# Lanes swapped on VectorE, router heads as columns, weights over GpSimd's queue, expert quarters moved

## The edit

The projection with swapped lanes is no longer computed by TensorE: VectorE multiplies the one projection by the sines (with the sign on the source lane) and by the cosines, and swaps the neighbouring lanes of the first product with a shuffle; GpSimd's sum of the two waits for the shuffle. The router heads are computed with the router's weights as the stationary side, 32 columns of the array for each of the four tiles of 128 nodes, copied out by ScalarE and turned by one transpose, with an expert quarter between. ScalarE's root for the next block is issued before its quarters. The experts' weights and the blank rows are loaded over GpSimd's queue and no longer over SyncE's. The first three node steps with quarters take two in place of one, and the other constants move; the quarters left for the gap ahead of the window loop go from six to one. In the direct part ScalarE refills each bank with the bias two quarters later than before.

```diff
+SWAPPED = [i ^ 1 for i in range(32)]
 def rotated(what, hq, i):                                  # GpSimd
     pool.wait_ge(s_ring[slot(what, i)], drained(what, i))
+    pool.wait_ge(s_swap, at(8, 4 + 4 * (1 - hq) + i + 1))
 def rotate(what, hq, i):                                   # VectorE
-    dve.tensor_tensor(t1[:, :], bank[:, 0, :], c, ALU.mult)
-    dve.tensor_tensor(t2[:, :], bank[:, 1, :], s, ALU.mult).then_inc(s_ring[slot(what, i)], 1)
+    dve.tensor_tensor(t2[:, :], bank[:, 0, :], s, ALU.mult).then_inc(s_mid, 1)
+    dve.wait_ge(s_mid, at(8, done + 1))
+    dve.tensor_tensor(t1[:, :], bank[:, 0, :], c, ALU.mult).then_inc(s_ring[slot(what, i)], 1)
+    dve.stream_shuffle(t2[:, :], t2[:, :], SWAPPED).then_inc(s_swap, 1)
 def project(what, hq, i):                                  # TensorE
-    for s in range(2):
-        for k in range(KK):
-            ins = pe.matmul(ps[slot(what, i)][:, s, :], wt[:, 2 * (i // 2) + s, k, P * hq:P * hq + P],
-                            xnT[:, k, HALF * (i % 2):HALF * (i % 2) + HALF], start=(k == 0), stop=(k == KK - 1))
+    for k in range(KK):
+        ins = pe.matmul(ps[slot(what, i)][:, 0, :], wt[:, i // 2, k, P * hq:P * hq + P],
+                        xnT[:, k, HALF * (i % 2):HALF * (i % 2) + HALF], start=(k == 0), stop=(k == KK - 1))
...
-PRE_NODES = (0, 0, 0, 1, 1, 1, 2, 2, 2, 2, 2, 2, 2, 2, 2, 2)
+PRE_NODES = (0, 0, 0, 2, 2, 2, 2, 2, 2, 2, 2, 2, 2, 2, 2, 2)
-PRE_LISTS = 33
-PRE_LATE = 10
-PRE_OPEN = 5
-PRE_UNIT = 13
+PRE_LISTS = 34
+PRE_LATE = 9
+PRE_OPEN = 8
+PRE_UNIT = 12
...
 # SyncE, before its loads of node blocks 2 to 15
-sp.dma_start(w1[:, :, :, :], w["w1"]).then_inc(s_w, 16)
-sp.dma_start(w2[:, :, :, :], w["w2"]).then_inc(s_w, 16)
-sp.wait_ge(s_mem, 1)
-sp.dma_start(found[P * JT:P * JT + 1, :], none[:, :]).then_inc(s_none, 16)
-for k in range(SPOTS):
-    sp.dma_start(spots_v[k], blanks).then_inc(s_blanks, 16)
 # GpSimd
+pool.dma_start(w1[:, :, :, :], w["w1"]).then_inc(s_w, 16)
+pool.dma_start(w2[:, :, :, :], w["w2"]).then_inc(s_w, 16)
+pool.wait_ge(s_mem, 1)
+pool.dma_start(found[P * JT:P * JT + 1, :], none[:, :]).then_inc(s_none, 16)
 for b in range(NBLK):
     ...
+    if b % 4 == 3:
+        pool.dma_start(spots_v[b // 4], blanks).then_inc(s_blanks, 16)
 # TensorE
 def heads(b):
-    for t in range(MTT):
-        for c in range(KK):
-            ins = pe.matmul(h_node[:, t, :], xnT[:, b % 2, c, P * t:P * t + P], wg[:, c, :],
-                            start=(c == 0), stop=(c == KK - 1))
-    ins.then_inc(s_h, 1)
+    for c in range(KK):
+        for t in range(MTT):
+            ins = pe.matmul(h_cols[HEADS * t:HEADS * t + HEADS, :], wg[:, c, :], xnT[:, b % 2, c, P * t:P * t + P],
+                            start=(c == 0), stop=(c == KK - 1), tile_position=(0, HEADS * t), skip_group_check=True)
+    ins.then_inc(s_hT, 1)
+def heads_by_row(b):
+    pe.wait_ge(s_hTs, b + 1)
+    if b >= 1:
+        pe.wait_ge(s_hsb, b)
+    pe.transpose(ps_h[:, 0:P], hT[:, :], ident[:, :]).then_inc(s_h, 1)
 for b in range(NBLK):
     turned(b)
-    pre(PRE_NODES[b])
+    pre(max(PRE_NODES[b] - 1, 0))
     heads(b)
+    pre(min(PRE_NODES[b], 1))
+    heads_by_row(b)
 # ScalarE
-if k < end and q % 2:
+if m is not LAST and k < end and q % 2:
     fill(k, q // 2, m)
+if m is LAST and k < end and q == 3:
+    fill(k, 0, m)
+if m is LAST and k > begin and q == 1:
+    fill(k - 1, 1, m)
+def deviation(b):
+    act.wait_ge(s_ve, b + 1)
+    act.activation(sd[:, :], ve[:, :], ACT.Sqrt).then_inc(s_sd, 1)
 for b in range(NBLK):
-    act.wait_ge(s_ve, b + 1)
-    act.activation(sd[:, :], ve[:, :], ACT.Sqrt).then_inc(s_sd, 1)
...
+    if b + 1 < NBLK:
+        deviation(b + 1)
...
+    act.wait_ge(s_hT, b + 1)
+    act.activation(hT[:, :], h_cols, ACT.Copy).then_inc(s_hTs, 1)
```

More of the change, by code:

```diff
@@ L110, in attention_layer @@
         sin = sb("sin", [P, L])
-        wt = sb("wt", [P, 6, KK, C])
+        wt = sb("wt", [P, 4, KK, C])
         ident = sb("ident", [P, P])
@@ L153, in attention_layer @@
         s_proj, s_rot, s_vps, s_vc = (sem(k) for k in ("proj", "rot", "vps", "vc"))
+        s_mid, s_swap = sem("mid"), sem("swap")
         s_sc, s_a, s_av, s_den, s_sum, s_pow = (sem(k) for k in ("sc", "a", "av", "den", "sum", "pow"))
@@ L452, in centre_values @@
                     dve.wait_ge(s_wt, 16)
-                    wv = wt[:, 4, :, :].rearrange("p k (h d) -> p (k h) d", d=KD)
+                    wv = wt[:, 2, :, :].rearrange("p k (h d) -> p (k h) d", d=KD)
                     dve.tensor_reduce(vsum[:, :], wv, AX.X, ALU.add).then_inc(s_csum, 1)
@@ L557, in values @@
                             ins = pe.matmul(ps[slot("v", i)][:, r // 2, C * (r % 2):C * (r % 2) + C], xnT[:, k, P * t:P * t + P],
-                                            wt[:, 4, k, :], start=(k == 0), stop=(k == KK - 1))
+                                            wt[:, 2, k, :], start=(k == 0), stop=(k == KK - 1))
                     ins.then_inc(s_vps, 1)
@@ L598, in turn @@
                                 ins = pe.matmul(ps[slot("op", i)][:, r // 2, C * (r % 2):C * (r % 2) + C],
-                                                g_t[:, k, P * t:P * t + P], wt[:, 5, k, :], start=(k == 0), stop=(k == KK - 1))
+                                                g_t[:, k, P * t:P * t + P], wt[:, 3, k, :], start=(k == 0), stop=(k == KK - 1))
                         ins.then_inc(s_op, 1)
@@ L637, in attention_constants @@
     phase = (index[:, None] * angle[None, :]).astype(np.float32).astype(np.float64)
-    sign = np.where(np.arange(KD) % 2 == 0, -1.0, 1.0)
+    sign = np.where(np.arange(KD) % 2 == 0, 1.0, -1.0)
     cos = np.tile(np.cos(phase).T, (HPQ, 1))
@@ L660 @@
 HSW = GF + GH
+HEADS = P // 4
 SUMW = GH + GF
@@ L733, in ffn_layer @@
         part = sb("part", [P, 3])
-        wg = sb("wg", [P, KK, GF + 2 * GH])
+        wg = sb("wg", [P, KK, HEADS])
         a_s = sb("a_s", [P, GF])
@@ L809, in ffn_layer @@
             tmp = sb("tmp", [P, MTT, GF])
+            hT = sb("hT", [P, P])
             with ExitStack() as coded:
@@ L879, in ffn_layer @@
         sums = late[:, 0:2 * P]
-        h_node = ps_h[:, 0:MTT * (GF + 2 * GH)].rearrange("p (t f) -> p t f", f=GF + 2 * GH)
+        h_node = ps_h[:, 0:MTT * HEADS].rearrange("p (t f) -> p t f", f=HEADS)
+        h_cols = ps_c[:, P:2 * P]
         hist = ps_h[:, 0:2 * P]
@@ L894, in ffn_layer @@
         s_w = sem("w")
+        s_hT, s_hTs = sem("hT"), sem("hTs")
         s_ident, s_gat_in = sem("ident"), sem("gat_in")
@@ L1184, in heads @@
                 pe.wait_ge(s_xnT, 2 * b + 2)
+                if b == 0:
+                    pe.wait_ge(s_wx, 1)
+                for c in range(KK):
[5 more added lines that the diff above has]
+                pe.wait_ge(s_hTs, b + 1)
                 if b >= 1:
                     pe.wait_ge(s_hsb, b)
-                else:
-                    pe.wait_ge(s_wx, 1)
-                for t in range(MTT):
-                    for c in range(KK):
-                        ins = pe.matmul(h_node[:, t, :], xnT[:, b % 2, c, P * t:P * t + P], wg[:, c, :],
-                                        start=(c == 0), stop=(c == KK - 1))
-                ins.then_inc(s_h, 1)
+                pe.transpose(ps_h[:, 0:P], hT[:, :], ident[:, :]).then_inc(s_h, 1)
             pe.wait_ge(s_ident, 16)
@@ L1383, in _ @@
             act.dma_start(iota[:, :], consts["iota_row"]).then_inc(s_gat_in, 16)
+            def deviation(b):
+                act.wait_ge(s_ve, b + 1)
+                act.activation(sd[:, :], ve[:, :], ACT.Sqrt).then_inc(s_sd, 1)
+            deviation(0)
             for b in range(NBLK):
                 s = b % 2
-                act.wait_ge(s_ve, b + 1)
-                act.activation(sd[:, :], ve[:, :], ACT.Sqrt).then_inc(s_sd, 1)
                 act.wait_ge(s_tr, b + 1)
@@ L1504, in score_columns @@
                 then(dve.tensor_copy(iota_ps, iota[:, :]))
+                then(dve.memset(wg[:, :, GF + 2 * GH:HEADS], 0.0))
                 for k, by in enumerate((a_s, a_d)):
@@ L2250 @@
     inputs = {k: np.asarray(v) for k, v in inputs.items()}
-    swapped = np.arange(C) ^ 1
     wq, wk, wv, wo = (inputs[f"L0_conv_W{k}"] for k in "qkvo")
@@ L2254 @@
         "x": np.ascontiguousarray(inputs["x"].reshape(M, C)),
-        "w_att": np.ascontiguousarray(np.stack([rows_first(w.T) for w in (wq, wq[swapped], wk, wk[swapped], wv, wo)], axis=1)),
+        "w_att": np.ascontiguousarray(np.stack([rows_first(w.T) for w in (wq, wk, wv, wo)], axis=1)),
         **attention_constants(),
```

## What the kernel has to compute

```python
# layer 0: attention with a rotary shift, then a mixture of experts; layer 1: a quantised 3x3 convolution, then experts
x = x + conv0(ln(x)); t = t + ffn0(ln(t)); x = x + conv1(ln(x)); t = t + ffn1(ln(t))

def rotate_every_two(x):
    x1 = x[..., ::2]
    x2 = x[..., 1::2]
    return jnp.stack((-x2, x1), axis=-1).reshape(x.shape)
def theta_shift(x, sin, cos):
    return x * cos + rotate_every_two(x) * sin
q = (xf @ Wq.T).reshape(B, L, H, KD).transpose(0, 2, 1, 3)      # B=8, L=1024, H=8, KD=32
k = (xf @ Wk.T * SCALING).reshape(B, L, H, KD).transpose(0, 2, 1, 3)
qr = theta_shift(q, sin_q, cos_q)
kr = theta_shift(k, sin_k[None, None], cos_k[None, None])
qk = jnp.einsum('bhqd,bhkd->bhqk', qr, kr) * mask[None]

# experts, twice: M = 8192 nodes of 256, 1048576 edges, 4 heads x 4 experts
h = (x_flat @ W_gat).reshape(M, HEADS, NUM_EXPERTS)
a_src = (h * att_src).sum(-1)
a_dst = (h * att_dst).sum(-1)
...   # softmax of the edges by target, their sum, a norm, the two best experts and their weights
for ei in range(NUM_EXPERTS):
    hh = jax.nn.gelu(x @ W1[ei] + b1[ei], approximate=False)
    out = out + g[..., None] * (hh @ W2[ei] + b2[ei])
```

## Baseline

| what | before |
|---|---|
| time, median of three | 3941.38 us |
| profiled execution: its own time / its span | 3949.22 us / 3947.4 us |
| mean granted TensorE clock | 0.939 |
| busy: TensorE / VectorE / ScalarE / GpSimd | 3500.9 / 2891.2 / 1489.5 / 1590.8 us |
| first half of the experts' matmuls (L1133), both layers | 1005.7 us for 2048 |
| second half (L1144), both layers | 983.7 us for 4096 |
| product with the decay on VectorE (L389) | 600.9 us for 512, 1216 ns each |
| GpSimd's pair sums (L253) | 600.9 us for 256, 2372 ns each |

### Profiler output for the unedited kernel

The page is one execution under the profiler, slowest core; times in us unless marked ns, Lnnn a source line. Parts: engine busy times, 40 slices in busy tenths (PEclk is TensorE's granted clock), DMA queues, the critical chain, the costliest instruction groups (busy, mean ns, idle before and its releaser), DMA issues. The chain is left out here.

```text
span 3947.4 us, 49916 instructions
## 1 busy us (share of the span) xinstructions
PE 3500.9 (89%) x16818; PEld 2016.7 (51%) x16818; DVE 2891.2 (73%) x6290; ACT 1489.5 (38%) x2073; POOL 1590.8 (40%) x1156
## 2 busy tenths in 40 slices
PE   7999999999994899999968988485899999969988
PEld 2333333333322665657745655265665657745655
DVE  4676676676675888999978337775888999979337
ACT  3565565565561542222213321221542222223321
POOL 4776676676771000038774400100000028774400
PEclk9999999999995999999989999686999999989999
DMA  3010010010004511011233337225510101233337
GB/s 151 12 33 4 31 33 9 25 33 14 19 22 168 182 59 44 28 38 36 45 53 60 137 143 278 89 75 174 190 66 34 38 33 41 45 54 59 137 140 281
DMA packets 150898, 307.24 MB, mean 78 GB/s; under 512 B 24676, under 2 KB 107124, under 8 KB 145540
## 3 DMA queue, kind: packets, MB, share of 16 engines
q1 hardware_dynamic: 98436, 186.07, 13.1%
q10 hardware_dynamic: 27328, 94.51, 6.3%
q0 software_dynamic: 24896, 23.49, 4.4%
HBM read 186.18 MB, written 117.83 MB: 77 GB/s over the span
## 5 line engine op out<-in xcount | busy, mean ns | idle before, releaser
L1133 PE MATMUL l_pu<-l_tt,l_w 128*128 128x512 f32 x2048 | 1005.7, 612 | 60.4 <-ACT l_hid L1338 46.8
L1144 PE MATMUL l_pd<-l_w,l_hid 128*128 128x256 f32 x4096 | 983.7, 383 | 11.0 <-ACT l_hid L1338 11.0
L1144 PEld LDWEIGHTS l_pd<-l_w,l_hid 128*128 128x128 f32 x4096 | 779.8, 193 | 292.9 <-issue 210.6
L1338 ACT ACTIVATE l_hid<-l_pu,l_b 128x512 f32<-128x512 f32 x512 | 349.8, 686 | 1024.6 <-PE l_pu L1133 1017.9
L389 DVE TENSOR_TENSOR at_pr<-at_ps,at_decay 128x1024 f32<-128x1024 f32 x512 | 600.9, 1216 | 179.9 <-PE at_ps L507 178.8
L307 ACT ACTIVATE at_ab<-at_pr 128x1024 f32<-128x1024 f32 x512 | 537.1, 1055 | 438.4 <-DVE at_pr L389 398.5
L253 POOL TENSOR_TENSOR at_ab<-at_ab 128x1024 f32<-128x1024 f32 x256 | 600.9, 2372 | 177.2 <-ACT at_ab L307 177.2
L1133 PEld LDWEIGHTS l_pu<-l_tt,l_w 128*128 128x128 f32 x2048 | 388.0, 196 | 329.2 <-issue 308.1
L1078 POOL DMA_INDIRECT l_g<-hs_rows,l_i_src x336 | 365.0, 1086 | 102.4 <-issue 102.4
L1071 POOL DMA_INDIRECT spots<-l_ad,l_i_row x128 | 175.3, 1369 | 570.4 <-DVEq L1741 531.8
L507 PE MATMUL at_ps<-at_qr,at_kr 32*128 32x512 f32 x2048 | 349.3, 644 | 14.5 <-issue 9.5
(11 more groups left out here) (366 smaller groups left out, 4144.8 us busy)
## 6 DMA issues: line engine op xcount, KB each, us to landing
ys<-l_yst ACTq DMA_DIRECT2D x112, 512.0 KB, 2.7
l_yb<-ys SPq DMA_DIRECT2D x28, 2048.0 KB, 10.5
l_tt<-tT ACTq DMA_DIRECT2D x36, 512.0 KB, 3.5
at_xt<-in_x SPq DMA_DIRECT2D x16, 1024.0 KB, 5.3
l_xt<-x SPq DMA_DIRECT2D x32, 512.0 KB, 4.1
tT<-l_xnT ACTq DMA_DIRECT2D x32, 512.0 KB, 4.6
l_xo<-x SPq DMA_DIRECT2D x28, 512.0 KB, 5.2
x<-at_xt SPq DMA_DIRECT2D x8, 1024.0 KB, 4.3
```

The costliest lines, as they stand in the source:

```text
L1133: ins = pe.matmul(ps_u[q % 2][:, :], w1[:, e, c, P * q:P * q + P], tt[:, s, c, :], start=(c == 0), stop=(c == KK - 1))
L1144: ins = pe.matmul(ps_d[r // 2][:, C * (r % 2):C * (r % 2) + C], hid[:, k % 2, c, P * r:P * r + P], w2[:, k % GE, c, :], start=False, stop= ...
L1338: act.activation(hid[:, k % 2, q, :], ps_u[q % 2][:, :], ACT.Gelu, bias=b1[:, k % GE, q:q + 1]).then_inc(s_act, 1)
```

## Timing with the edit

New time over old: 0.9687, so faster.

The changed kernel takes 3823.55 us (median of eight runs, 3815.29 to 3826.40) against 3946.14 us for the kernel before on the same chips: 122.6 us less, a ratio of 0.9687 with a 95% interval of 0.9677 to 0.9698.

What follows compares the result with a forecast made beforehand. The prediction took TensorE to bound attention and the node blocks, and GpSimd's gathers to carry the chain after them. From 3941 us it took 105 for attention and 10 for both expert layers: 3826 us, 3788 to 3864 in 8 of 10 cases.

Steps and rivals of the forecast that it cites:

- The main cause: Attention: TensorE is the bound, busy 143.5 of 150 us; sparing half of each of 64 projections wins 105 us.
- The size of the projection: Attention: a projection takes 3.9 us; half of each of 64, about 1.9 us, is 122 us in all.
- inside the idle time it has there today: Attention, VectorE: shuffle of 0.68 us and a short wait, 45 us in 64 rotations, fit idle 2.9 us before each.
- such waits: Attention, TensorE: 105 us of the 122 us are won, the rest goes to waits at the banks.
- A node block is bound by TensorE: Experts' layers, nodes: TensorE bounds a node block, busy 85.5 of 90 us.
- the heads in both layers: Experts' layers, node blocks: heads fall from 1.9 to 1.1 us a block, some 6 us in each layer.
- Loading the weights over GpSimd's queue: Experts' layers, nodes: node loads no longer stand behind the weights, perhaps 5 us more.
- The quarters moved there win next to nothing: Experts' layers, beside GpSimd's gathers: TensorE idles there (93 of 125 us busy), so moved quarters win next to nothing.
- The charge for the extra quarters: Experts' layers: three extra quarters early in nodes, one in lists, cost 3.9 us each, partly in TensorE's idle time.
- The later refills: Experts' layers, at the end: the later refills may win 3 us per layer.

## Review

### Why the prediction was right, and where its parts were not

The prediction was 3826 us and the time is 3823.55 us. That it is right to 3 us is luck in good part: two errors cancelled, and the time before came out at 3946.14 us where the prediction started from 3941. It gave attention 105 us and all of the expert layers 10 us. With attention's part alone the kernel took 3862.5 us, 85.3 us less than before; the expert layers gave the rest, about 37 us. So attention was put some 20 us too high and the expert layers 27 us too low.

**The main cause** was forecast: TensorE bounds attention and was spared half of each of 64 projections. Each fell from 3.70 to 1.98 us, and the 85.3 us that attention's part gives alone are 70% of the 122.6 us measured.

**The size of the projection** was somewhat off: half of 3.9 us, times 64, was taken as 122 us. The 3.9 us are the mean of a stretch in which most took 3.70 us, and 3.70 fell to 1.98 us, by a little less than half. The work that went is 64 x 1.72 = 110 us; summed over all of attention, the projections' busy time fell from 241.6 to 134.8 us, 107 us.

**That VectorE's shuffle fits "inside the idle time it has there today"** was the step that failed in attention. VectorE did stand idle 2.9 us ahead of each rotation, but it waited there for the projection, and that wait shrank with the projection, to 1.1 us. The shuffle of 0.74 us stands between the projection and the decay products that free the scores' banks, so TensorE waits for it. With the shuffle and the two waits that belong to it left out, attention took 29.0 us less and the kernel 31.0 us less, and attention's gain came to 113 us, all that was taken off TensorE. TensorE's waits for the decay products ahead of the scores were 24.7 us shorter without it. The prediction had set aside 17 us for such waits; they took 25 to 29 us. A small part of it goes with TensorE's granted clock, which was 0.97 with the shuffle and 0.99 without in two of the eight images.

**"A node block is bound by TensorE"**, of which it is busy for 85.5 of 90 us, was right for the most part but missed the root, ScalarE's standard deviation, for which VectorE and then TensorE waited in each block. The heads fell by 0.95 us a block, where 0.8 was estimated; 0.8 us in 16 blocks is 12.8 us a layer, and the prediction counts 6 without saying why. The later blocks fell from 10.18 to 9.0 us, and 0.7 us of that comes with the root: with the moved quarters and the early root but the old heads, a block took 9.50 us. The heads and the root together, without anything else, gave 25.9 us, where the prediction had some 12 us for the heads in both layers and nothing for the root; neither was measured without the other or the moved quarters. Loading the weights over GpSimd's queue, for which it had 5 us a layer, gave about 1 us in each node stage, measured with the later refills.

**"The quarters moved there win next to nothing"** was said of the quarters beside GpSimd's gathers, and there it held: from the first gather to the gates the change took 420.5 us in both layers, against 419.6 and 416.1 us before. The win came in the stage ahead, which the prediction did not look at. The 64 stores to `spots` fell from 107.2 us to 97.3 and 97.5 us in the two layers, 20 us together, and they did so with the moved quarters alone (98.2 and 97.0 us). GpSimd's issue of a store takes 0.96 us if it starts just ahead of VectorE's larger one-hot product, and 3.03 us if it starts just behind it; before, eight of the 64 took about 3.0 us, and after, two.

**The charge for the extra quarters** of 3.9 us each was wrong in both directions. With only the quarters moved the kernel took 4033.6 us, 86 us more than before: the quarter just ahead of ScalarE's root was now one that empties and refills an output bank, VectorE waited 5.7 us for the root and not 1.4, and the node stages grew by 48 and 50 us. With the root in front as well it took 3925.7 us, 17 us less than before, and the node stages were 5.6 and 4.7 us shorter than before, extra quarters included. The change carries both, so the 86 us never show in it. That the quarters would fall partly into TensorE's idle time was right: before, TensorE was busy for only 35 of the first 78.5 us of layer 0's node stage.

**The later refills** were put at 3 us a layer. With them and the other queue alone the kernel took 9.0 us less; the traces do not divide these clearly. The parts measured one by one sum to 85.3 (attention), 25.9 (heads and root), 17.1 (moved quarters and root) and 9.0, in all 137.3 us, 14.7 more than the whole change. The early root is counted twice there. In the two node stages the three parts of the expert layers gave 24.0, 10.3 and 1.9 us one by one and 24.0 us together, so 12.2 of the 14.7 us lie where the root acts. The convolution, which the change does not touch, took 237.4 us before, 233.5 after and 233.8 us with attention's part alone, but 236 to 237 us in the other five; this was not explained.

### What to carry to other kernels

Idle time of an engine just ahead of an operation is free for more work only if what ends it stays as it is: where it is a wait for the very work that a change shortens, new work behind it lies on the path again. Work that is placed by counts among other engines' work has a phase as well as an amount, here which of two quarters empties a bank; look at what stands between it and the one small result that another engine waits for, and issue that first. When a part of a change is measured alone, measure it also with the part that it leans on: here one part cost 86 us alone and gained with one other.

### What the runs showed of the hardware

An indirect DMA's issue on GpSimd took 0.96 us beside VectorE's maxima, and 3.03 us when it started 0.08 us after a bf16 product of 128 x 4096 with both inputs in SBUF; started 0.03 to 0.05 us ahead of it, it took 0.96 us. The product took 2.28 to 2.29 us in both cases. Its start differed: 1.13 to 1.14 us after that of the smaller product ahead of it where the issue came behind, and 1.25 to 1.27 us, or more, where the issue came ahead, in the kernel before as in that with the moved quarters and the root. Whether the issue causes this 0.12 us was not tested. So an issue that starts second is held until 0.84 us after the product's end, while a product that starts second starts some 0.12 us later at most on that account; a shift of 0.1 us between the two decided 10 us in a stage. The Trainium skill (SBUF — State Buffer, "Who interferes with whom") says that such a product contends with an instruction of GpSimd that reads SBUF, and that issue order decides who blocks. The trace agrees for the issue that comes second, and shows no block of the product's length or near it for the product that does. The Trainium skill also infers that descriptor generation is not held up by a `tensor_tensor`, and here the issue is held, 3.03 us for 0.96.

Sixteen head matmuls on four column groups, 128 columns each with 32 stationary columns, took 0.64 us, 40 ns each, where sixteen with 24 moving and 128 stationary columns took 1.86 us, 116 ns each. With the small side stationary the same products took a third of the time; how much of that is the smaller weights and how much the four groups side by side was not separated.
